# Three seams of a fused attention and feed-forward kernel: where the last stores are waited for, how the last block leaves, and when the row bias is added

## The chip, the cores and the metric

One core of one Trainium2 chip. A NeuronCore has five engines that run their own instruction streams and meet at semaphores: TensorE (PE in the profile; PEld is its weight load), VectorE (DVE), ScalarE (ACT), GpSimd (POOL) and SyncE (SP, which here only issues DMAs). The metric is device time in microseconds (us) for one execution.

## The reference

The input x is 4 sequences of 2048 rows of 256 numbers, in float32. Four layers follow each other, each added to x:

```python
x = x + attention(layernorm(x), W_q, W_k, W_v, W_o, b_o)     # causal, 16 heads of 16
x = x + ffn(layernorm(x), ...)
x = x + mix(layernorm(x), time_decay, Wk, Wv, Wr, Wo)        # a decaying sum along the sequence, gated
x = x + ffn(layernorm(x), ...)

def ffn(x):
    h = butterfly(x @ W_exp + b_exp, up_weights)             # 256 -> 1024, ten linear stages
    h = gelu(h + up_bias)
    h = butterfly(h, down_weights)
    return h @ W_con + b_con + down_bias                     # 1024 -> 256
```

## The kernel before

The rows are worked on in 16 blocks of 512 rows (4 per sequence); a block lies in on-chip memory (SBUF) as 128 partitions x 4 row groups x 256 columns. The program has four phases, each in its own `nc.Block()`: at the end of a phase all five engines meet at a barrier, so a phase starts only when the last of them has arrived.

1. `consts_phase` folds the butterfly stages into two dense matrices.
2. `project_phase` normalises the 16 blocks, makes Q, K and V, splits each Q and K into a rounded high part and a rest (`part`, tiles `a_parts`), and stores the parts to DRAM with 4 DMAs of 512 KB a block. After its last store, SP waits until all of them have landed (L617), and only then arrives at the barrier.
3. `attention_phase` works through 16 units (a sequence and four heads each). For each unit it first takes the row maxima ("peaks": PE products into `p_peak`, which DVE reduces to `part_max`), then the scores, their exponentials on ACT and the product with V. The first unit's 46 leading peak steps stand at the front of the phase with nothing beside them. Their operands (`q_op`, `k_op` of unit 0) were loaded during phase 2. SP starts the phase with two DMAs that write rows of ones into `k_op` of unit 1, POOL with two memsets of `v_op` and a copy. `k_op` of unit 1 and `v_op` lie partly where `part` lay.
4. `block_passes` walks the 16 blocks twice. Pass one (t = 0 to 15) is the attention's output product and the first feed-forward layer, pass two (t = 16 to 31) the mix layer and the second feed-forward layer.

The engines of phase 4 are written as pipelines one block apart. In the `body` of block t, PE runs the up product of t (L1593, `d_h`), the layer product of t+1, the down product of t for three of the four row groups (L1605, `d_y`, 72 matmuls), then the turn (transpose) of the normalised rows of t+1 (`turns_b`, L1547, `d_turn<-ident,d_xn`), then the last row group of the down product (24 matmuls). Meanwhile DVE's `front` makes `x_mid` of t+1, its statistics, and, after POOL has made the inverse standard deviation (`rstd`, L1295), the normalised rows `d_xn` in four instructions (L1332). The turn waits for these.

POOL's `body` of block t is: normalise the attention sums of t+1 and add the first row bias to the rows (pass one only, L1702 and L1708), or in pass two the inverse deviation of the mix layer's normalisation; then the inverse deviation of t; then `x_bias = x_mid + row_bias` in four instructions (L1312). `x_bias` is read only by `back`, where DVE adds the down product to it and so makes the block's output in place (L1431), a block later.

The last block has nothing after it: PE makes all 96 down matmuls, signals `y_ready` once, DVE adds in two halves, signals `x_ready` once, and SP stores the block with one DMA of 512 KB (L1281).

## Time and profile before

| | |
|---|---|
| median of 3 runs | 2817.57 us (2812.14 to 2818.63) |
| the profiled execution, its own time | 2828.78 us |
| its span, first to last instruction | 2827.1 us |
| PE busy | 91% of the span, 18392 matmuls |
| DVE / ACT / POOL busy | 76% / 61% / 20% |
| mean granted PE clock | 0.957 of full |

The profiled execution took 11.2 us longer than the median of the runs, and 1.7 us of its time lie outside its span. Phase 3 begins at about 248 us and phase 4 at about 1838 us of the span. In the rows below "PEclk" is the clock granted to PE as a share of full speed (0.5 is 1.2 GHz, 1.0 is 2.4 GHz); a bracket such as [0.66 <-DVE d_xn L1332] says how long the engine sat idle before the row and what ended it.

### The profile page before, as it was taken

Reading aid. Unit: us, or ns where it says so; the run is one execution under the profiler, and the core shown is the slowest. Engines: PE = TensorE matmul, PEld = TensorE weight load, DVE = VectorE, ACT = ScalarE, POOL = GpSimd, SP = SyncE. Lnnn points to the kernel's source line nnn. Section 1 sums busy time; section 2 is a strip of 40 time slices with the busy share of each in tenths; the row PEclk is TensorE's granted clock in tenths of the full one; section 3 lists DMA queues with packets and bytes.
Section 4 is the critical chain, followed back from the end, with each engine's and each line's share of the span. In section 5 each row is a group of like instructions: output and inputs, shape, how many; then the busy total and the mean of one; then the engine's idle time right before and its main releaser. Section 6 shows DMA issues by size and latency. Waiting matters only on the chain. (4 is left out here: it accounts for less than half of the span.)

```text
span 2827.1 us, 49380 instructions
## 1 busy us (share of the span) xinstructions
PE 2578.2 (91%) x18392; PEld 1594.7 (56%) x18392; DVE 2148.1 (76%) x3086; ACT 1713.1 (61%) x3167; POOL 566.0 (20%) x1208
## 2 busy tenths in 40 slices
PE   3797899999999999999999999869999999999998
PEld 2675333333333333333333333259999988888887
DVE  6666889888988998899889987046555677777774
ACT  4342577777777777777777777534444444444443
POOL 0211111111121112111211121133233221111120
PEclk7897799999999999999999999679999999999999
DMA  6593320333023203220322021321111000000000
GB/s 157 193 295 140 54 58 11 62 58 56 12 62 58 56 13 62 58 55 13 62 58 56 13 62 34 104 96 46 39 37 46 16 1 16 23 16 16 16 16 23
DMA packets 116428, 160.39 MB, mean 57 GB/s; under 512 B 42139, under 2 KB 75678, under 8 KB 110046
## 3 DMA queue, kind: packets, MB, share of 16 engines
q1 hardware_dynamic: 102734, 152.73, 21.4%
q10 hardware_dynamic: 13456, 4.50, 0.8%
q8 instruction: 148, 2.42, 0.4%
q14 instruction: 90, 0.74, 0.1%
HBM read 94.14 MB, written 61.34 MB: 55 GB/s over the span
## 5 line engine op out<-in xcount | busy, mean ns | idle before, releaser
L1041 ACT ACTIVATE prob<-p_score 128x512 f32<-128x512 f32 x2176 | 1141.9, 602 | 420.1 <-PE p_score L1065 417.7
L993 DVE TENSOR_REDUCE part_max<-p_peak 128x2 f32<-128x1024 f32 x896 | 1062.8, 1217 | 124.3 <-PE p_peak L1098 119.2
L1065 PE MATMUL p_score<-q_op,k_op 50*128 50x512 f32 (+3 forms) x2560 | 862.0, 424 | 66.0 <-DVE part_max L993 27.2
L1098 PE MATMUL p_peak<-k_op,q_op 48*128 48x512 f32 (+3 forms) x2560 | 864.8, 438 | 13.0 <-DVE part_max L993 11.4
L1065 PEld LDWEIGHTS p_score<-q_op,k_op 50*128 50x128 f32 x2560 | 406.9, 189 | 588.9 <-DVE part_max L993 314.6
L1121 PE MATMUL p_out<-prob,v_op 128*32 128x512 f32 (+3 forms) x5120 | 605.7, 555 | 22.5 <-ACT o_t L1047 22.5
L1098 PEld LDWEIGHTS p_peak<-k_op,q_op 48*128 48x128 f32 x2560 | 399.4, 192 | 28.7 <-DVE part_max L993 24.1
L1605 PE MATMUL d_y<-down_half,d_hidden 128*128 128x256 f32 x3072 | 383.6, 285 | 2.6 <-DVE d_hidden L1386 2.6
L1593 PE MATMUL d_h<-d_x_t,up_half 128*128 128x512 f32 x1536 | 371.4, 399 | 11.6 <-DVE d_x_t L1381 5.9
L1605 PEld LDWEIGHTS d_y<-down_half,d_hidden 128*128 128x128 f32 x3072 | 372.6, 190 | 4.0 <-DVE d_hidden L1386 3.1
L1593 PEld LDWEIGHTS d_h<-d_x_t,up_half 128*128 128x128 f32 x1536 | 286.4, 189 | 85.2 <-ACT d_gelu L1500 12.2
L950 POOL TENSOR_SCALAR_AFFINE_SELECT prob<-prob 128x256 f32<-128x256 f32 (+1 forms) x448 | 191.5, 442 | 562.6 <-ACT prob L1041 562.6
L1481 ACT ACTIVATE d_x_t<-d_turn 128x512 fp32r<-128x512 f32 x64 | 34.8, 596 | 383.3 <-PE d_turn L1547 383.3
L1386 DVE TENSOR_TENSOR d_hidden<-d_gelu,d_hidden 128x512 fp32r<-128x512 f32 x256 | 170.6, 687 | 106.1 <-ACT d_hidden L1504 106.1
L1500 ACT ACTIVATE d_gelu<-d_h,hidden_bias 128x512 f32<-128x512 f32 x256 | 174.6, 688 | 96.8 <-PE d_h L1593 96.6
L1121 PEld LDWEIGHTS p_out<-prob,v_op 128*32 128x32 f32 x5120 | 108.8, 109 | 200.9 <-issue 92.9
L996 DVE TENSOR_REDUCE part_max<-p_peak 128x8 f32<-128x1024 f32 x128 | 153.4, 1219 | 25.0 <-PE p_peak L1098 24.6
L968 POOL TENSOR_SCALAR big<-neg_max 128x16 f32<-128x16 f32 x64 | 16.3, 254 | 705.7 <-DVE neg_max L1010 705.7
L1504 ACT ACTIVATE d_hidden<-d_gelu 128x512 fp32r<-128x512 f32 x256 | 156.1, 622 | 0.0
L1293 POOL TENSOR_SCALAR d_var_eps<-d_mean_var 128x4 f32<-128x4 f32 x48 | 15.4, 321 | 680.9 <-DVE d_mean_var L1325 680.9
L1332 DVE TENSOR_SCALAR d_xn<-d_x_mid,d_mean_var,d_rstd 128x256 f32<-128x256 f32 x128 | 96.9, 816 | 59.1 <-issue 57.5
L1089 PE MATMUL p_peak<-above,pick 64*128 64x256 bf16 (+1 forms) x1280 | 115.1, 258 | 21.9 <-DVE part_max L993 14.0
(123 smaller groups left out, 2137.8 us busy)
## 6 DMA issues: line engine op xcount, KB each, us to landing
q_op<-q_parts SPq DMA_DIRECT2D x96, 256.0 KB, 6.4
k_op<-k_parts SPq DMA_DIRECT2D x96, 256.0 KB, 6.6
q_parts<-a_parts SPq DMA_DIRECT2D x32, 512.0 KB, 4.0
k_parts<-a_parts SPq DMA_DIRECT2D x32, 512.0 KB, 5.8
ctx<-o_t SPq DMA_DIRECT2D x64, 256.0 KB, 3.7
x_early<-in_L_attn_a_x SPq DMA_DIRECT2D x16, 512.0 KB, 6.4
num<-ctx SPq DMA_DIRECT2D x64, 128.0 KB
inv_rows<-inv SPq DMA_DIRECT2D x64, 128.0 KB
```

The lines of the kernel that those rows point to most:

```text
L950: ins = pool.affine_select(out=part, in_=part, compare_op=ALU.is_ge, fill=0.0, base=0, pattern=[[0, part.shape[1]], [1, P]], channel_multi ...
L993: dve.tensor_reduce(part_max[:, g, 2 * p:2 * p + 2, at], tile, AX.X, ALU.max)\
L996: dve.tensor_reduce(part_max[:, g, 2 * p:2 * p + 2, SLOTS - 1:SLOTS + 3], tile.rearrange("p b (x w) -> p b x w", w=P), AX.X, ALU.max)\
L1041: act.activation(prob[:, i % ST.PBUF, par, :], p_s[:, ST.place(z, s, par)], ACT.Exp, scale=SCALE)\
L1065: return pe.matmul(out[:, at:at + n], k_op[z][half(par, ROWS), p, kb * P:(kb + 1) * P], q_op[z][half(par, ROWS), p, q0:q0 + n], start=True ...
L1098: return pe.matmul(bank[:, at:at + n], q_op[y][half(par, PROD), p, q0:q0 + P], k_op[y][half(par, PROD), p, key:key + n], start=start, stop ...
L1121: return pe.matmul(p_o[32 * h:32 * h + 2 * HD, q0:q0 + n], v_op[y][:, kb, h, :], prob[:, slot, h % 2, at:at + n], start=start, stop=stop, ...
L1386: dve.tensor_tensor(hidden[1][:, m], gelu[:, m % RAW], hidden[0][:, m], ALU.subtract)\
L1500: act.activation(gelu[:, m % RAW], p_h[:, m % 2], ACT.Gelu, bias=k.hidden_bias[:, m:m + 1]).then_inc(gelu_done, 1)
L1504: act.activation(hidden[0][:, m - 1], gelu[:, (m - 1) % RAW], ACT.Copy).then_inc(h_high, 1)
L1593: ins = pe.matmul(p_h[:, m % 2], k.up_half[l][:, c, m * P:(m + 1) * P], x_t[r][:, c], start=(c == 0 and l + r == 0), stop=(c == CT - 1 and ...
L1605: ins = pe.matmul(p_y[:, a], hidden[l][:, m, a * P:(a + 1) * P], k.down_half[r][:, m], start=(m == 0 and l + r == 0), stop=(m == HT - 1 an ...
```

## The change

It has three parts. First, the semaphores of the parts' stores move out of phase 2, SP no longer waits for them before the barrier, and in phase 3 SP and POOL each wait for them before they write where `part` lay. Second, POOL's `x_bias` of block t waits until DVE's normalisation of block t is done. Third, in the last block the down product is issued as two halves that each signal `y_ready`, DVE adds each half when it is there and signals `x_ready` for each, and SP stores two halves of 256 KB.

```diff
@@ project_phase
-        stored = [sem(f"a_stored{i}") for i in range(2)]
+        stored = k.parts_stored
...
             store(BATCH - 1, BPS - 1)
-            for z in range(2):
-                sp.wait_ge(stored[z], 16 * 2 * CT * NBLK // 2)
@@ attention_phase
+        def parts_out(eng):
+
+            for z in range(2):
+                eng.wait_ge(k.parts_stored[z], 16 * 2 * CT * NBLK // 2)
+
         @block.sync
         def _(sp):
+            parts_out(sp)
             ones_rows(k, sp, 1)
...
         @block.gpsimd
         def _(pool):
+            parts_out(pool)
             for z in range(2):
                 pool.memset(v_op[z][:, :, :, HD:2 * HD], 1.0).then_inc(ones_made, 1)
@@ block_passes: store, POOL body, back, down, PE body
-                sp.dma_start(out_tiles[t], resident(t)).then_inc(stored[z], 16)
+                if (b, j) != LAST:
+                    sp.dma_start(out_tiles[t], resident(t)).then_inc(stored[z], 16)
+                    return
+                for i in range(2):
+                    if i:
+                        wait(sp, x_ready, along(first, b, j) + 2)
+                        apart(sp)
+                    sp.dma_start(out_tiles[t][:, 2 * i:2 * i + 2], resident(t)[:, 2 * i:2 * i + 2])\
+                        .then_inc(stored[z], 16)
...
                 wait(pool, x_ready, t - 1)
+                wait(pool, xn_done[1], t + 1)
                 for a in range(TT):
                     ins = pool.tensor_tensor(x_bias[:, z, a], x_mid[:, z, a], k.row_bias[:, 1], ALU.add)
...
+                last = (first, b, j) == (False, *LAST)
                 for a in range(2):
+                    if last and a:
+                        wait(dve, y_ready, t + 2)
                     ins = dve.tensor_tensor(out[:, 2 * a:2 * a + 2], p_y[:, 2 * a:2 * a + 2],
                                             x_bias[:, z, 2 * a:2 * a + 2], ALU.add)
+                    if last and not a:
+                        ins.then_inc(x_ready, 1)
                 ins.then_inc(x_ready, 1)
...
-                if hi == TT:
+                if hi == TT or (lo, hi) == (0, TT // 2):
                     ins.then_inc(y_ready, 1)
...
                 else:
-                    down(first, b, j, 0, TT)
+                    down(first, b, j, 0, TT // 2)
+                    down(first, b, j, TT // 2, TT)
```

**SP at the first seam.** SP's stream around the barrier between phases 2 and 3, before (a_stored0 and a_stored1 count the landed stores; the second branch is the start of phase 3):

```order
L583 DMA q_parts<-a_parts 128x2x512
L583 DMA k_parts<-a_parts 128x2x512 x2
L525 UNCONDITIONAL_BRANCH [waits a_stored1,a_stored0]
L870 UNCONDITIONAL_BRANCH [waits barrier_Pool_Activation_PE_DVE_SP_release]
L803 DMA k_op_54<-ones 2x8x512 x2
L908 DMA q_op_51<-shift_turned 2x4x128 [waits b_turn_done]
L908 DMA q_op_51<-shift_turned 2x4x128 x3
```

and now:

```order
L583 DMA q_parts<-a_parts 128x2x512
L583 DMA k_parts<-a_parts 128x2x512 x2
L525 UNCONDITIONAL_BRANCH
L873 UNCONDITIONAL_BRANCH [waits barrier_Pool_Activation_PE_DVE_SP_release]
L801 DMA k_op_54<-ones 2x8x512 [waits a_stored1,a_stored0]
L801 DMA k_op_54<-ones 2x8x512
L912 DMA q_op_51<-shift_turned 2x4x128 [waits b_turn_done]
```

The wait for the stores has moved from the branch that ends phase 2 to the first DMA of phase 3, behind the barrier.

**POOL in phase 4.** POOL's stream from the start of phase 4, before (the two rows of d_var_eps and d_rstd are one inverse deviation):

```order
L1293 TENSOR_SCALAR d_var_eps<-d_mean_var 128x4 [waits d_stats_done1]
L1295 TENSOR_TENSOR d_rstd<-d_var_eps,minus_half 128x4 [waits d_eps_added1]
L1702 TENSOR_TENSOR num<-num,inv_rows 128x1024 [waits sums_loaded1,inverse_loaded]
L1708 TENSOR_TENSOR x_all<-x_all,row_bias 128x256 x4
L1312 TENSOR_TENSOR d_x_bias<-d_x_mid,row_bias 128x256 x4
L1702 TENSOR_TENSOR num<-num,inv_rows 128x1024 [waits sums_loaded0,inverse_loaded]
L1708 TENSOR_TENSOR x_all<-x_all,row_bias 128x256 x4
L1293 TENSOR_SCALAR d_var_eps<-d_mean_var 128x4 [waits d_stats_done1]
L1295 TENSOR_TENSOR d_rstd<-d_var_eps,minus_half 128x4 [waits d_eps_added1]
L1312 TENSOR_TENSOR d_x_bias<-d_x_mid,row_bias 128x256 x4
```

and now, the last six of these:

```order
L1722 TENSOR_TENSOR num<-num,inv_rows 128x1024 [waits sums_loaded0,inverse_loaded]
L1728 TENSOR_TENSOR x_all<-x_all,row_bias 128x256 x4
L1306 TENSOR_SCALAR d_var_eps<-d_mean_var 128x4 [waits d_stats_done1]
L1308 TENSOR_TENSOR d_rstd<-d_var_eps,minus_half 128x4 [waits d_eps_added1]
L1326 TENSOR_TENSOR d_x_bias<-d_x_mid,row_bias 128x256 [waits d_xn_done1]
L1326 TENSOR_TENSOR d_x_bias<-d_x_mid,row_bias 128x256 x3
```

The order of the instructions is the same; the first of the four adds has a wait for d_xn_done1, which counts DVE's normalisations, so the adds can no longer start beside them.

**DVE and SP at the end.** DVE's last rows before:

```order
L1431 TENSOR_TENSOR x_all<-d_y,d_x_bias 128x512 [waits d_bias_done,d_y_ready]
L1431 TENSOR_TENSOR x_all<-d_y,d_x_bias 128x512
L1386 TENSOR_TENSOR d_hidden_28029<-d_gelu,d_hidden_28028 128x512 [waits d_h_high] x8
L1431 TENSOR_TENSOR x_all<-d_y,d_x_bias 128x512 [waits d_bias_done,d_y_ready]
L1431 TENSOR_TENSOR x_all<-d_y,d_x_bias 128x512
```

and now, with SP's last rows after them:

```order
L1448 TENSOR_TENSOR x_all<-d_y,d_x_bias 128x512 [waits d_bias_done,d_y_ready]
L1448 TENSOR_TENSOR x_all<-d_y,d_x_bias 128x512
L1400 TENSOR_TENSOR d_hidden_28031<-d_gelu,d_hidden_28030 128x512 [waits d_h_high] x8
L1448 TENSOR_TENSOR x_all<-d_y,d_x_bias 128x512 [waits d_bias_done,d_y_ready]
L1448 TENSOR_TENSOR x_all<-d_y,d_x_bias 128x512 [waits d_y_ready]
...
L1287 DMA out<-x_all 128x4x256 [waits d_x_ready] x15
L1293 DMA out<-x_all 128x2x256 [waits d_x_ready] x2
L1168 UNCONDITIONAL_BRANCH [waits d_stored1,d_stored0]
```

The second of the last two adds has its own wait for y_ready, and the sixteenth store has become two of half the size.

## Rows read from the trace of the kernel before

**Rows 1.** The page, part 1: busy time of each engine over the span.

```profile
PE 2578.2 (91%) x18392; PEld 1594.7 (56%) x18392; DVE 2148.1 (76%) x3086; ACT 1713.1 (61%) x3167; POOL 566.0 (20%) x1208
```

**Rows 2.** Waits of PE, 1900 to 2828 us: total us, times, longest.

```profile
PE d_turn L1547 <- DVE d_xn L1332: 11.4, 17, 0.8
```

**Rows 3.** Timeline of the last pipelined block: start us, us, engine, line, op.

```profile
2787.16 2.95 POOL L1312 TENSOR_TENSOR d_x_bias<-d_x_mid,row_bias 128x256 f32<-128x256 f32 x4
2787.28 2.98 DVE L1332 TENSOR_SCALAR d_xn<-d_x_mid,d_mean_var,d_rstd 128x256 f32<-128x256 f32 x4 [1.61 <-issue]
...
2790.32 1.09 PE L1547 MATMUL d_turn<-ident,d_xn 128*128 128x128 f32 x8 [0.66 <-DVE d_xn L1332]
...
2792.08 1.29 DVE L1381 TENSOR_TENSOR d_x_t<-d_turn,d_x_t 128x512 fp32r<-128x512 f32 x2 [1.82 <-ACT d_x_t L1481]
...
2794.09 11.36 PE L1593 MATMUL d_h<-d_x_t,up_half 128*128 128x512 f32 x48
```

**Rows 4.** Timeline of DVE, 2310 to 2340 us: a normalisation with POOL idle.

```profile
2319.21 1.38 DVE L1332 TENSOR_SCALAR d_mix_rows<-x_all,d_mean_var,d_rstd 128x256 f32<-128x256 f32 x4 [0.39 <-issue]
```

**Rows 5.** Timeline of a block of pass one, 2050 to 2082 us.

```profile
2051.83 3.00 DVE L1332 TENSOR_SCALAR d_xn<-d_x_mid,d_mean_var,d_rstd 128x256 f32<-128x256 f32 x4 [1.61 <-issue]
...
2055.29 2.39 POOL L1702 TENSOR_TENSOR num<-num,inv_rows 128x1024 f32<-128x1024 f32 x1 [0.60 <-issue]
...
2057.02 1.29 DVE L1381 TENSOR_TENSOR d_x_t<-d_turn,d_x_t 128x512 fp32r<-128x512 f32 x2 [2.19 <-ACT d_x_t L1481]
...
2076.72 0.23 POOL L1293 TENSOR_SCALAR d_var_eps<-d_mean_var 128x4 f32<-128x4 f32 x1 [16.25 <-DVE d_mean_var L1325]
```

**Rows 6.** Timeline of PE, 2789.3 to 2790.5 us: before a turn that waits.

```profile
2789.02 0.64 PE L1605 MATMUL d_y<-down_half,d_hidden 128*128 128x256 f32 x4
```

**Rows 7.** Timeline of PE, 2081.3 to 2081.8 us: a turn that does not wait.

```profile
2081.06 0.76 PE L1605 MATMUL d_y<-down_half,d_hidden 128*128 128x256 f32 x5
2081.65 0.38 PE L1547 MATMUL d_turn<-ident,d_xn 128*128 128x128 f32 x2
```

**Rows 8.** Timeline of the second block of pass one, 1855 to 1905 us.

```profile
1892.42 2.94 DVE L1332 TENSOR_SCALAR d_xn<-d_x_mid,d_mean_var,d_rstd 128x256 f32<-128x256 f32 x4 [8.96 <-issue]
...
1895.41 1.97 PE L1547 MATMUL d_turn<-ident,d_xn 128*128 128x128 f32 x8 [6.71 <-DVE d_xn L1332]
```

**Rows 9.** Timeline of the first seam, 222 to 276 us.

```profile
242.01 2.16 SPq L583 DMA_DIRECT2D k_parts<-a_parts  x2
242.44 1.21 ACT L745 ACTIVATE v_all<-a_v 128x256 f32<-128x256 f32 x4 [2.15 <-PE a_v L784]
...
248.52 0.39 PE L1089 MATMUL p_peak<-above,pick 64*128 64x128 bf16 x4 [6.11 <-PEq L525]
```

**Rows 10.** Waits of SP: total us, times, longest us.

```profile
SPq L617 <- DMA k_parts<-a_parts: 3.8, 1, 3.8
```

**Rows 11.** Windows: stretch, busy us by engine, PEclk, DMA share, GB/s.

```profile
247.00:248.00 1.00, 0.00 (x0) 0.00 (x0) 0.00 (x0) 0.00 (x0) 0.00 (x0) 0.70 0.53 191
260.00:280.00 20.00, 13.71 (x60) 6.06 (x58) 19.75 (x26) 0.00 (x0) 1.24 (x6) 0.50 0.00 1
300.00:320.00 20.00, 16.95 (x90) 7.74 (x92) 16.71 (x19) 10.59 (x20) 3.94 (x8) 0.61 0.61 94
```

**Rows 12.** Timeline of the last block: the last product and its adds.

```profile
2808.07 14.36 PE L1605 MATMUL d_y<-down_half,d_hidden 128*128 128x256 f32 x96 [2.62 <-DVE d_hidden L1386]
2822.47 1.29 DVE L1431 TENSOR_TENSOR x_all<-d_y,d_x_bias 128x512 f32<-128x512 f32 x2 [14.45 <-PE d_y L1605]
```

**Rows 13.** The DMA view: transfers, size of each, median us to landing.

```profile
out<-x_all SPq DMA_DIRECT2D x16, 512.0 KB, 2.8
...
down_matrix_dram<-down_matrix SPq DMA_DIRECT2D x4, 256.0 KB, 2.4
```

**Rows 14.** Timeline of ACT, 1750 to 1835 us: exponentials of the last unit.

```profile
1760.53 2.07 ACT L1041 ACTIVATE prob<-p_score 128x512 f32<-128x512 f32 x4 [0.54 <-PE p_score L1065]
...
1805.13 2.08 ACT L1041 ACTIVATE prob<-p_score 128x512 f32<-128x512 f32 x4 [1.99 <-PE p_score L1065]
```

More of the change, by code:

```diff
@@ L1285, in _ @@
             for z in range(2):
-                sp.wait_ge(stored[z], 16 * NBLK // 2)
+                sp.wait_ge(stored[z], 16 * (NBLK // 2 + z))
         @block.gpsimd
@@ L1727, in shared_semaphores @@
     k.x_second = sem("x_second")
+    k.parts_stored = [sem(f"a_stored{i}") for i in range(2)]
 def hybrid_block(nc, w):
```

## Prediction, made before the changed kernel was run

> **What bounds the kernel now.** I read the page first: PE is busy for 2578.2 of the 2827.1 us and no other engine comes near it [rows 1]. So an edit is worth what it takes out of PE's idle time, or out of the two ends where PE has nothing to do. The second view is the list of waits on PE over phase 4. One wait there stands in most blocks of pass two: the turn of the normalised rows waits for DVE's normalisation, 17 times, 11.4 us in all [rows 2]. The third view is the timeline around one such wait. The reader is to see that POOL's bias adds start at 2787.16 and DVE's normalisation at 2787.28, that both take about 3 us side by side, and that PE's turn starts at 2790.32 after 0.66 us idle [rows 3]. The same four-instruction operation on the same shapes takes 1.38 us where POOL is idle [rows 4]. The last views are the seam in front of attention and the last block [rows 9, 12].
>
> **The change, part by part.**
>
> *The row bias behind the normalisation.* Nothing is added but a wait. The four adds of a block start when the normalisation ends, about 1.5 us later than now, and the normalisation should take 1.38 in place of 2.98 us, 1.60 less [rows 3, 4]. How much of that is PE's? The idle time is counted from a modelled end of the last matmul, so I take starts. Before a waiting turn the fourth matmul of a piece of 0.64 us ends at 2789.66; with 0.28 us for a single one it started at about 2789.38, and the turn came at 2790.32, 0.94 later [rows 3, 6]. Without a wait the last of five started at 2081.82 - 0.28 = 2081.54 and the turn at 2081.65, 0.11 later [rows 7]. The wait thus costs 0.83 us, and 1.60 less removes it with 0.77 to spare. 17 x 0.83 = 14.1 us. The lower end is the listed idle time, 11.4 [rows 2]; as the normalisation has room to spare, I take 14.1. In the other blocks of pass one the turn does not wait [rows 7], and a faster normalisation is worth nothing, with one exception: the second block of pass one, where PE stands idle for 6.71 us and the normalisation of 2.94 us is the last link before the turn [rows 8]. There the gain is 2.94 - 1.38, about 1.5 us (0 if another link behind it, such as the attention sums of the next block, takes its place; 1.6 at most). The very first normalisation of phase 4 runs beside other POOL work that is not moved, so it stays.
>
> What is queued behind the new wait: in pass one POOL's normalisation of the sums for the next block and the first row bias, in pass two the next inverse deviation. All of it slides by some 1.5 us. POOL then stands idle for 16.25 us before the next inverse deviation [rows 5], which covers that ten times. The reader of the adds' result is DVE's final add, a block later.
>
> Does the later work of POOL slow another DVE instruction? DVE's next one is the low half of the turned rows, 1.29 us at 2792.08 without POOL beside it [rows 3], and also 1.29 at 2057.02 with POOL's 2.39 us multiplication beside it since 2055.29 [rows 5]. It reads PSUM and one SBUF tile; I cost it at nothing. The Trainium skill, GPSIMD Engine Reference, section Specifications, says that GpSimd and VectorE share their SBUF interfaces and contend when the DVE instruction runs in a two-port mode or has two SBUF inputs. By that rule the normalisation is slowed and the turned rows' subtraction is not, as the rows show; it speaks against the change only if the moved adds reached DVE's subtractions of the hidden rows, which have two SBUF inputs. They don't: started at about 2788.7 they end by 2791.7, and the next up product starts only at 2794.09 [rows 3], so no hidden row exists yet.
>
> *The first seam.* SP's last store is issued by 242.01 + 2.16 = 244.17; ACT's last copy ends at 243.65, and PE has been idle since 248.52 - 6.11 = 242.41 [rows 9]. SP then waits 3.8 us for the stores to land [rows 10], and PE starts 0.55 us after that wait. Without it SP arrives at 244.17, still the last, and PE starts at about 244.7: 3.8 us earlier. What moves behind the barrier is hidden: POOL's memsets and copy, and SP's two DMAs, are first needed by the score stage, which in this trace comes after 300 us [rows 11]; a wait that ends at 248 costs nothing there. Everything in attention starts with PE's first peak products, so all of it should shift by 3.8. The lower bound is 0, if some engine arrived late; these rows show none. Instructions of the barrier stay the same.
>
> *The last block.* The product itself stays, 96 matmuls [rows 12]. The first half's add and store lie beside the second half's 48 matmuls. After the last matmul one add remains of the two that take 1.29, so 0.65 goes. The last store is 256 KB in place of 512: 2.8 us to landing for the block's store, 2.4 for the nearest 256 KB store from SBUF to DRAM [rows 13], so 0.4 less; half of 2.8, or 1.4, is the most it could be. I take 1.0 for the end, bounds 0.6 and 2.0. The Trainium skill, DMA: Bandwidth & Descriptors, section on the two cost components, gives a fixed part of about 2.0 us and bytes over 436 GB/s; by it alone the half store would save 0.6 and the end would be worth 1.2 instead of 1.0. Ahead of the last product PE waits as before.
>
> **Sum.** 14.1 + 1.5 + 3.8 + 1.0 = 20.4 us (15.8 to 21.5 with all the lower or upper bounds, the seam's zero kept for a rival). The profiled execution took 2828.78 us, so it would become 2808.4. It was 11.2 us above the median of the runs, 2817.57; against that median the forecast is **2797.2 us**, 0.7% faster. A measurement of this kernel can tell about 0.3%, 8.5 us, from no change.
>
> Where the 11.2 us may come from matters for the range. At the end of attention a group of four exponentials takes 2.07 + 0.54 = 2.61 us in one place and 2.08 + 1.99 = 4.07 in another [rows 14], 1.46 us apart, with ACT waiting for PE; the last product takes 14.36 us where 96 starts at the 0.12 us spacing of rows 7 take 11.5 [rows 7, 12]. Both look like stretches at the 1.2 GHz level. When they fall can differ by a few groups, so I allow 7 us either way around any case.
>
> **The rivals.**
>
> *The clock stays up after the seam.* The grant falls inside 247 to 248 us, with PE idle since 242.41, and then stays at 0.50 (1.2 GHz) through 260 to 280 and is 0.61 over 300 to 320 [rows 9, 11]. PE would now be back at 244.7, before that fall. The Trainium skill, TensorE: Matmul & The Clock Gate, Part 1, says that an idle engine is throttled and activity releases it, and by that rule alone the shorter pause could keep 2.4 GHz. Against it: with PE at work for 13.71 of 20 us the grant stayed low, and DVE is busy for 19.75 of those 20 [rows 11], so a faster PE gains nothing there. Only the score stage behind it could, at most 3 or 4 groups of 1.46: 5 us, 2792. Chance 0.07.
>
> *POOL is not what slows the normalisation.* Then the wait buys nothing, 15.6 us drop out, and the time is 2812.8. For it: both engines start on the same signal, so a slow start could be common to both. Against: 1.38 and 2.98 for the same work. Chance 0.05.
>
> *The seam gives nothing,* because the barrier or the first peaks wait for something the trace hides: 2801. Chance 0.03.
>
> *POOL's queue becomes the bound (slower).* The adds end 1.5 us later; were POOL without slack, each of 31 blocks would lengthen by that, 46 us: 2843. It decides as soon as POOL's idle time before the next inverse deviation is below 1.5; it is 16.25 [rows 5]. Chance 0.02.
>
> *The contention moves to the turned rows (slower).* If the subtraction of 1.29 us stretched as the normalisation does, by 2.98 / 1.38, it would take 2.8; it now ends 0.7 us before the up product starts [rows 3], so PE would lose 0.8 in 31 blocks, 24 us: 2821. It decides from 0.66 us a block. Rows 5 speak against it. Chance 0.03.
>
> *Nothing is worth anything:* 2817. Chance 0.02.
>
> **How the numbers follow.** The forecast has 0.78. Its own range is 2790 to 2804. The range 2789 to 2807 takes in the warm seam and the dead seam and most of the luck in the clock. Below 2809.1 lie the forecast, the warm and the dead seam: 0.88, less 0.03 for bad luck, so 0.85 faster; 0.11 the same; 0.04 slower.
>
> **What would show it.** In the changed kernel's trace the normalisation of a block takes about 1.4 us with POOL's adds starting at its end; the 17 waits of the turn are gone from PE's list; SP's wait of 3.8 us at the end of the projection is gone, with PE's gap there about 2.3 us; after the last matmul one add of 0.65 us stands. I would be wrong if the normalisation stayed near 3 us, if PE's list showed a new wait in each block of pass two in place of the old one, or if the end of attention spent much more time at 1.2 GHz than now.

## The result, and the profile after

The changed kernel takes **2792.57 us** in the median (2784.49 to 2798.09 in five runs), against 2814.86 us (2808.08 to 2823.30 in six runs) for the kernel before; three of those six are the runs shown ahead of the prediction. The ratio is 0.9915, with a 95% interval of 0.9890 to 0.9941: 0.85% faster, or 22.3 us between the medians. The forecast was 2797.2, with a range of 2789 to 2807. A sixth run of the changed kernel took 11512 us, for a reason that nothing here shows; it is left out.

The profiled execution took 2789.61 us, with a span of 2787.8. The page, part 1:

```profile
PE 2552.5 (92%) x18392; PEld 1586.9 (57%) x18392; DVE 2098.7 (75%) x3086; ACT 1712.9 (61%) x3167; POOL 560.8 (20%) x1208
```

Against [rows 1] DVE is busy 49 us less, for the same 3086 instructions. 31 normalisations that are 1.6 us shorter make just that. The waits of PE from 1850 us to the end (total us, times, longest), all of them:

```profile
PE d_h L1612 <- ACT d_gelu L1519: 5.7, 15, 0.4
PE d_turn L1566 <- DVE d_xn L1346: 5.3, 1, 5.3
PE d_y L1624 <- DVE d_hidden L1400: 2.6, 1, 2.6
```

Only one wait of a turn for the normalisation is left in that stretch, that of the second block; the 17 of [rows 2] are gone. The timeline of the last pipelined block and of the end of the kernel (start us, us, engine, line, op, idle time before and what ended it):

```profile
2752.95 1.38 DVE L1346 TENSOR_SCALAR d_xn<-d_x_mid,d_mean_var,d_rstd 128x256 f32<-128x256 f32 x4 [1.61 <-issue]
2754.48 2.80 POOL L1326 TENSOR_TENSOR d_x_bias<-d_x_mid,row_bias 128x256 f32<-128x256 f32 x4 [1.62 <-DVE d_xn L1346]
...
2755.16 1.04 PE L1566 MATMUL d_turn<-ident,d_xn 128*128 128x128 f32 x8
...
2756.87 1.29 DVE L1395 TENSOR_TENSOR d_x_t<-d_turn,d_x_t 128x512 fp32r<-128x512 f32 x2 [2.53 <-ACT d_x_t L1500]
...
2772.86 11.62 PE L1624 MATMUL d_y<-down_half,d_hidden 128*128 128x256 f32 x96 [2.62 <-DVE d_hidden L1400]
2778.83 0.69 DVE L1448 TENSOR_TENSOR x_all<-d_y,d_x_bias 128x512 f32<-128x512 f32 x1 [6.03 <-PE d_y L1624]
2779.60 6.05 SPq L1293 DMA_DIRECT2D out<-x_all  x2
2784.51 0.69 DVE L1448 TENSOR_TENSOR x_all<-d_y,d_x_bias 128x512 f32<-128x512 f32 x1 [4.98 <-PE d_y L1624]
```

The normalisation takes 1.38 us where it took 2.98 [rows 3], POOL's adds start 0.15 us after its end, the turn no longer waits, and the subtraction of the turned rows still takes 1.29 us, though POOL is at work beside its first 0.4 us. At the end one add of 0.69 us stands after the last matmul. The DMA view (transfers, size, median us to landing):

```profile
out<-x_all SPq DMA_DIRECT2D x15, 512.0 KB, 2.8
out<-x_all SPq DMA_DIRECT2D x2, 256.0 KB, 2.1
```

The seam in front of attention, first in the timeline of 222 to 262 us, then SP's list of waits:

```profile
243.49 2.18 SPq L583 DMA_DIRECT2D k_parts<-a_parts  x2
243.92 1.21 ACT L743 ACTIVATE v_all<-a_v 128x256 f32<-128x256 f32 x4 [2.15 <-PE a_v L782]
...
246.12 0.29 PE L1094 MATMUL p_peak<-above,pick 64*128 64x128 bf16 x4 [2.24 <-PEq L525]
```

```profile
SPq L871 <- DMA k_parts<-a_parts: 4.3, 1, 4.3
```

PE comes back 0.45 us after SP issued its last store (243.49 + 2.18 = 245.67), after a gap of 2.24 us in place of 6.11 [rows 9]. SP's wait now stands in phase 3, where PE's peak products need nothing from it.

**Which part of the span changed.** The profiled executions are 39.3 us apart in span, far more than the medians. I cut each span at four instructions: PE's gap at the seam, from PE's first product of attention to its first of phase 4, from there to the end of PE's last matmul, and from there to the end of the span.

| kernel (profiled execution) | gap at seam | attention | phase 4 | end |
|---|---|---|---|---|
| before | 6.11 | 1593.0 | 980.9 | 4.6 |
| after | 2.24 | 1575.6 | 962.8 | 3.3 |
| difference | 3.9 | 17.4 | 18.1 | 1.3 |

The columns add up to 40.7; the stretch ahead of the gap is 1.5 us longer in the changed kernel's profile (PE's last product there ends at 243.9 us, against 242.4), and in the profiles below that end lies anywhere from 240.7 to 243.9 us.

The 17.4 us in attention belong to no edit. 13.9 of them lie in the exponentials of the last unit; up to there the profiles of all kernels but `warm_lead` need 1468 to 1475 us from PE's first product of attention. In the last unit a group of four exponentials takes 2.61 us while PE has 2.4 GHz, and 4.07 at 1.2 GHz [rows 14]. Windows of the two kernels there (busy us by engine, then the granted clock); first the kernel before:

```profile
1780.00:1790.00 10.00, 9.10 (x44) 2.32 (x37) 0.00 (x0) 6.49 (x13) 0.00 (x0) 0.66 0.95 312
...
1800.00:1810.00 10.00, 9.22 (x32) 2.62 (x28) 0.00 (x0) 4.96 (x10) 0.00 (x0) 0.50 0.00 0
1810.00:1820.00 10.00, 9.48 (x33) 2.30 (x33) 0.00 (x0) 5.42 (x11) 0.00 (x0) 0.50 0.01 2
```

and the changed one:

```profile
1780.00:1790.00 10.00, 8.19 (x48) 2.38 (x48) 0.25 (x1) 8.22 (x16) 0.00 (x0) 1.00 0.58 199
1790.00:1800.00 10.00, 8.18 (x48) 2.40 (x48) 0.00 (x0) 7.97 (x16) 0.00 (x0) 1.00 0.00 0
1800.00:1810.00 10.00, 8.69 (x56) 3.33 (x56) 0.00 (x0) 7.47 (x15) 3.12 (x8) 0.93 0.01 2
```

At the lower level ACT gets 10 or 11 exponentials in 10 us, at the upper one 16. Worked out from the granted clock in windows of 10 us from 1700 us to where attention ends (1840 us before, 1820 us after), the stretches at 1.2 GHz add up to 57 us before and 15 after, in kernels whose code is the same there. At 1.46 us a group of 4.07, an estimate, 42 us more of them cost 15 us. So one profile against another says 39, and the change is worth what the other three columns and the medians say: 22 or 23.

### The profile page after: what moved, and what is told of

Same layout as the page of the kernel before. It is cut to its first block and busy times, and to the rows that moved or that the text cites. A ratio compares the mean times of both kernels' runs of the same rounds, so it can differ in the third digit from the quotient of the medians.

```text
span 2787.8 us, 49412 instructions
## 1 busy us (share of the span) xinstructions
PE 2552.5 (92%) x18392; PEld 1586.9 (57%) x18392; DVE 2098.7 (75%) x3086; ACT 1712.9 (61%) x3167; POOL 560.8 (20%) x1208
## 5 line engine op out<-in xcount | busy, mean ns | idle before, releaser
L1070 PE MATMUL p_score<-q_op,k_op 50*128 50x512 f32 (+3 forms) x2560 | 853.4, 419 | 67.8 <-DVE part_max L998 27.2
L1126 PE MATMUL p_out<-prob,v_op 128*32 128x512 f32 (+3 forms) x5120 | 595.8, 547 | 22.9 <-ACT o_t L1052 22.9
L1612 PE MATMUL d_h<-d_x_t,up_half 128*128 128x512 f32 x1536 | 371.4, 399 | 11.6 <-DVE d_x_t L1395 5.9
L1094 PEld LDWEIGHTS p_peak<-above,pick 64*128 64x128 bf16 x1280 | 37.7, 95 | 168.6 <-DVE part_max L998 96.7
```

Of the source, the lines that this page charges most:

```text
L1070: return pe.matmul(out[:, at:at + n], k_op[z][half(par, ROWS), p, kb * P:(kb + 1) * P], q_op[z][half(par, ROWS), p, q0:q0 + n], start=True ...
L1126: return pe.matmul(p_o[32 * h:32 * h + 2 * HD, q0:q0 + n], v_op[y][:, kb, h, :], prob[:, slot, h % 2, at:at + n], start=start, stop=stop, ...
L1612: ins = pe.matmul(p_h[:, m % 2], k.up_half[l][:, c, m * P:(m + 1) * P], x_t[r][:, c], start=(c == 0 and l + r == 0), stop=(c == CT - 1 and ...
```

## Experiments

Three questions: which of the three edits is worth what; does the slow normalisation come from POOL; and does the clock at the two places where it falls belong to the change.

### The edits one by one: `bias_only`, `seam_only`, `tail_only`

Each is the kernel before with one part of the change alone.

```diff
bias_only:
                 wait(pool, x_ready, t - 1)
+                wait(pool, xn_done[1], t + 1)
seam_only:  a_stored0/1 waited for by SP and POOL at the start of phase 3, not by SP at the end of phase 2
tail_only:  the last block in two halves (PE, DVE, SP)
```

> Only the row bias behind the normalisation, the rest as before. My theory (POOL's adds slow DVE's normalisation from 1.38 to 2.98 us): 14.1 us from 17 waits and 1.5 us from the second block of pass one, 15.6 us or 0.55% faster, ratio 0.9945; the waits of the turn on the normalisation leave PE's list except for one of about 5.3 us. Rival (both are slow for a common reason and the moved adds only trade places): ratio 1.000, normalisation near 3 us. The listed idle time alone (11.4 us) would give 0.9955.

> Only the stores of the parts waited for inside attention, the rest as before. My theory: 3.8 us, ratio 0.9987, too little for the median to show clearly, so the profile decides: PE idle 2.3 us at the seam in place of 6.1, and the clock back at 1.2 GHz within a few us in spite of the shorter pause. Rival (the clock stays up): 5 us more, ratio 0.997, and PEclk near 1.0 from 250 to 300 us. Rival (another wait takes its place): PE idle still near 6 us.

> Only the last block in halves, the rest as before. My theory: 1.0 us, ratio 0.9996, not to be told from no change in the median; in the profile the time from the end of the last product to the end of the span falls from 4.7 us to 3.7 or less. Rival (the half store lands no sooner): 4.0 us.

Measured, beside one median of 2816.32 us (29 runs, 2806.23 to 2837.13) of the kernel before:

| kernel | median (runs) | ratio, 95% | gap | attention | phase 4 | end |
|---|---|---|---|---|---|---|
| bias_only | 2799.49 (12) | 0.9946, 0.9921 to 0.9971 | 6.12 | 1607.0 | 963.1 | 4.6 |
| seam_only | 2823.62 (12) | 1.0015, 0.9984 to 1.0046 | 2.22 | 1599.6 | 980.5 | 4.6 |
| tail_only | 2816.60 (10) | 0.9997, 0.9968 to 1.0025 | 6.11 | 1586.1 | 979.8 | 3.3 |

`bias_only` holds most of the gain. Its phase 4 is 17.8 us shorter than the kernel before's, and all its 17 waits are gone. (1.2 of the 17.8 is no work of the edit: the last product took 13.14 us in this profile and 14.36 in the kernel before's.) `tail_only` shortens its own column by 1.3 us, which the medians cannot show.

`seam_only` is a miss. Its gap is 3.9 us shorter as expected, but its median is 7 us above the kernel before's instead of 4 below. Six of its twelve runs lie at 2806 to 2816, and six at 2831 to 2839. The profiled one is of the upper kind, 2831.14, and its windows say where the time is:

```profile
1740.00:1750.00 10.00, 8.40 (x68) 3.34 (x64) 4.39 (x10) 7.57 (x15) 1.24 (x6) 1.00 0.18 60
1750.00:1760.00 10.00, 9.48 (x33) 2.22 (x33) 0.00 (x0) 5.44 (x11) 0.00 (x0) 0.50 0.48 155
...
1810.00:1820.00 10.00, 9.48 (x31) 2.47 (x27) 0.00 (x0) 4.48 (x9) 0.00 (x0) 0.50 0.01 2
```

The clock falls at 1750 us, within the last unit, and stays at 1.2 GHz to its end: 87 us in windows up to 1840 us, against 57 in the kernel before. So a gain of 3.9 at the seam can vanish in what the clock does 1500 us later. `before_warm`, `warm_end` and `no_seam_warm`, below, take that clock out of the comparison.

### Is it POOL? `no_adds`

The kernel before, but POOL doesn't make `x_bias` at all. The kernel leaves the second row bias out: DVE's final add takes `x_mid` in its place.

```diff
-                for a in range(TT):
-                    ins = pool.tensor_tensor(x_bias[:, z, a], x_mid[:, z, a], k.row_bias[:, 1], ALU.add)
-                ins.then_inc(bias_done, 1)
+                pool.nop(nofuse=True).then_inc(bias_done, 1)
...
-                                            x_bias[:, z, 2 * a:2 * a + 2], ALU.add)
+                                            x_mid[:, z, 2 * a:2 * a + 2], ALU.add)
```

> The kernel before, with the second row bias left out altogether: POOL makes no adds, and the block's output is made from x_mid. If POOL's adds are what slows the normalisation, it takes 1.38 us and the time is that of bias_only, 15.6 us under before, ratio 0.9945; anything that no_adds gains beyond bias_only is what the moved adds still cost in their new place (theory: 0). If the adds are not the cause: normalisation near 3 us and ratio 1.000.

2795.06 us (6 runs), ratio 0.9911 (0.9880 to 0.9942). The normalisation of its last pipelined block:

```profile
2774.28 1.38 DVE L1330 TENSOR_SCALAR d_xn<-d_x_mid,d_mean_var,d_rstd 128x256 f32<-128x256 f32 x4 [1.60 <-issue]
```

Its phase 4 takes 961.8 us, against 980.9 before and 963.1 in `bias_only`. With the adds gone the waits are gone, as they are with the adds moved; and from the third block on the up products start as far apart in both kernels (26.32 us in pass one, 31.86 in pass two), so the moved adds cost nothing there. The 4.4 us between the two medians are within their scatter. The rival that POOL does not slow the normalisation falls.

### How far can the adds slide? `adds_at_turned`, `adds_at_hidden`

The changed kernel, with POOL's adds held back until ACT has copied the first turned rows, or until the first hidden row of the block exists.

```diff
-                wait(pool, xn_done[1], t + 1)
+                wait(pool, copied_b, CT * t + 1)        # adds_at_turned
+                wait(pool, h_high, HT * t + 1)          # adds_at_hidden
```

> The changed kernel with POOL's adds made to wait for ACT's first copy of the turned rows, so that they lie beside DVE's subtraction of the turned rows (PSUM and one SBUF tile). Theory (that subtraction is not slowed, by rows 5): it stays at 1.29 us for two, the passes stay within 1 us of the changed kernel's 962.8, ratio of the changed kernel's own, 0.9915. Rival (contention moves with the adds): 2.8 us for two, 24 us over 31 blocks, ratio 1.000 or so.

> The changed kernel with POOL's adds made to wait for the first hidden tile of their own block, so that they lie beside DVE's subtractions of the hidden rows, which read two SBUF tiles. Theory (these contend): each subtraction beside them takes over 0.69 us or the adds take over 2.80 us for four; PE feels it only if a hidden row is late, which has 3 us or more of slack before the down product, so the passes grow by 0 to 3 us. Rival (no contention between two tensor-tensor operations): 0.69 and 2.80 as they are, nothing changes.

`adds_at_turned`: 2793.89 us (4 runs), ratio 0.9926 (0.9897 to 0.9954), phase 4 962.1 us against 962.8 in the changed kernel. Its last pipelined block:

```profile
2763.00 1.29 DVE L1395 TENSOR_TENSOR d_x_t<-d_turn,d_x_t 128x512 fp32r<-128x512 f32 x2 [2.54 <-ACT d_x_t L1500]
2763.11 2.83 POOL L1326 TENSOR_TENSOR d_x_bias<-d_x_mid,row_bias 128x256 f32<-128x256 f32 x4 [4.12 <-ACT d_x_t L1500]
```

The subtraction reads PSUM and one SBUF tile, and takes 1.29 us with the adds exactly beside it. The rival that the contention would move to the turned rows is dead, and not only out of reach.

`adds_at_hidden`: **2844.72 us** (4 runs), ratio 1.0115 (1.0088 to 1.0143). No theory had foreseen the size. Phase 4 grows by 57 us, in pass one, where most up products start 31.0 us apart and not 26.32. Its timeline there:

```profile
2200.53 4.18 POOL L1326 TENSOR_TENSOR d_x_bias<-d_x_mid,row_bias 128x256 f32<-128x256 f32 x4 [13.61 <-ACT d_hidden L1523]
...
2204.03 4.04 DVE L1388 TENSOR_TENSOR d_a_low<-num,d_a_t 128x512 fp32r<-128x512 f32 x2
2204.68 2.85 POOL L1722 TENSOR_TENSOR num<-num,inv_rows 128x1024 f32<-128x1024 f32 x1
...
2207.49 4.61 POOL L1728 TENSOR_TENSOR x_all<-x_all,row_bias 128x256 f32<-128x256 f32 x4
2208.00 5.25 DVE L1400 TENSOR_TENSOR d_hidden<-d_gelu,d_hidden 128x512 fp32r<-128x512 f32 x5
...
2213.31 10.31 PE L1624 MATMUL d_y<-down_half,d_hidden 128*128 128x256 f32 x72 [2.04 <-DVE d_hidden L1400]
```

The same subtraction and the same 72 matmuls in the changed kernel's pass one:

```profile
1888.68 1.29 DVE L1388 TENSOR_TENSOR d_a_low<-num,d_a_t 128x512 fp32r<-128x512 f32 x2
...
1947.76 8.70 PE L1624 MATMUL d_y<-down_half,d_hidden 128*128 128x256 f32 x72
```

Here POOL's adds, and the multiplication and the first row bias queued behind them, all slide onto DVE instructions with two SBUF inputs. Both sides stretch: DVE's two subtractions to 4.04 us, POOL's adds from 2.80 to 4.18. PE then waits 2.04 us for the hidden rows, and its list names that wait 15 times with 29.4 us in all; its 72 matmuls take 10.31 us where they take 8.7 in the changed kernel. The matmuls are longer because the clock fell behind the wait:

```profile
2214.00:2217.00 3.00, 3.00 (x16) 3.00 (x16) 2.23 (x9) 0.00 (x0) 0.36 (x2) 0.50 0.26 100
```

The one block of pass one in which the grant stayed up took 29.45 us. So of the 4.7 us a block some 1.5 are PE's clock, and most of the rest is what PE waited for.

The expectation had costed the four adds alone. What stands behind them in POOL's queue slides with them, and cost more: in pass two, where neither the multiplication nor the first row bias is queued, the adds lie beside the hidden rows as well, and the blocks stay 31.86 us apart as in the changed kernel.

This is the case that the Trainium skill names in GPSIMD Engine Reference, section Specifications: GpSimd and VectorE contend when the VectorE instruction has two SBUF inputs. By that rule the trace agrees, with 4.04 us here; that section gives no size. The normalisation has one SBUF tile as its input, so it would have to fall under the section's other case, a two-port mode; in which mode it runs no run here shows, only that POOL's adds slow it.

### Is the fall of the clock at the seam the change's to win? `warm_lead`

In the changed kernel PE is back 3.9 us sooner, and its clock still falls. Windows of the changed kernel:

```profile
247.00:248.00 1.00, 0.12 (x2) 0.00 (x0) 1.00 (x2) 0.00 (x0) 0.00 (x0) 1.00 1.01 381
248.00:249.00 1.00, 0.68 (x8) 0.42 (x8) 1.00 (x1) 0.00 (x0) 0.00 (x0) 0.90 1.01 373
249.00:250.00 1.00, 0.84 (x8) 0.68 (x8) 1.00 (x2) 0.00 (x0) 0.00 (x0) 0.50 0.05 18
260.00:280.00 20.00, 14.09 (x62) 6.11 (x60) 19.79 (x23) 0.00 (x0) 1.24 (x6) 0.50 0.01 2
```

`warm_lead` is the changed kernel with one 128x512 bf16 matmul, into a free PSUM bank, in each leading step:

```diff
                     peak_bank(v, y, j, 0).then_inc(peak_ready, 1)
+                if u == 0 and s < -1:
+                    pe.matmul(p_s[:, s % ST.RING], pick[:, 0], above[:].rearrange("p a b c -> p (a b c)"),
+                              start=True, stop=True, skip_group_check=True)
```

> The changed kernel with one extra PE matmul of 128 by 512 in each of the 45 leading peak steps, into a bank of p_score that is written afresh later; it changes no result. Theory: DVE's reduction of 1.18 us a step bounds this stretch, so the extra matmul fits in PE's idle time at 2.4 GHz; if it holds the clock, the first score groups after 300 us gain up to 5 us. Rival (the clock falls all the same): PE needs 0.80 + 0.43 us a step, just over DVE's 1.18, and the stretch gets 2 to 3 us longer.

2797.72 us (6 runs), ratio 0.9944 (0.9925 to 0.9963). The rival was right in kind: PE is busy all the time and the full clock is not granted. Its size was not: the first exponential comes 62.45 us after PE's first product of attention in place of 56.38, so the stretch grew by 6.1 us and not by 2 to 3.

```profile
260.00:280.00 20.00, 19.90 (x73) 7.17 (x71) 18.45 (x21) 0.00 (x0) 1.24 (x6) 0.50 0.01 2
280.00:300.00 20.00, 20.00 (x71) 7.24 (x71) 18.21 (x17) 0.00 (x0) 0.82 (x4) 0.50 0.00 0
```

DVE, which sets the pace there, falls from 19.79 to 18.45 us of 20: the extra matmuls at 1.2 GHz now hold it up.

The shorter pause did leave a little beyond its 3.9 us. The changed kernel's first two peak steps still ran at the full clock, and its first exponential comes 0.4 us sooner after PE's first product (56.38 us, against 56.82 in the kernel before). Over the kernels with the seam's part, `warm_lead` apart, it is 56.36 to 56.77, and 56.82 to 56.84 in those without.

### The end of attention with the clock held: `warm_end`, `before_warm`, `no_seam_warm`, `warm_slot2`, `warm_slot1`

`warm_end` is the changed kernel with one such matmul in each step of the last unit's end; `before_warm` is the kernel before with the same, and `no_seam_warm` is `warm_end` with the seam's part undone. `warm_slot2` and `warm_slot1` put two and one between the score products of every second step, where PE has some slack.

```diff
warm_end:
+                if u == UNITS - 1 and N - ST.LEAD + 1 <= s < N:
+                    if s == N - ST.LEAD + 1:
+                        pe.wait_ge(peak_taken, N * UNITS)
+                    pe.matmul(p_m[:, s % 4], pick[:, 0], above[:].rearrange("p a b c -> p (a b c)"),
+                              start=True, stop=True, skip_group_check=True)
warm_slot2 (warm_slot1 with range(1)), ahead of the score products of a step:
+                if u == UNITS - 1 and N - ST.LEAD + 1 <= s < N and ST.tiles[s][2] == 1:
+                    pe.wait_ge(peak_taken, N * UNITS)
+                    for i in range(2):
+                        pe.matmul(p_m[:, (s + i) % 4], pick[:, 0], ...)
```

> The changed kernel with one extra PE matmul of 128 rows by 512 columns (into a bank of p_peak that nothing reads any more) in each of the last 45 steps of the last attention unit; it changes no result. Theory (the scatter of this kernel, 2784 to 2798 us here and 2806 to 2837 for the kernel before, comes from stretches at 1.2 GHz at the end of attention, where each group of four exponentials takes 4.07 in place of 2.61 us): if the extra work holds the clock at 2.4 GHz, attention gets shorter than the 1575.6 us of the changed kernel's profile, to about 1565, the time falls by 5 to 15 us and the spread of the runs to under 5 us. Rival (the extra matmul, 0.22 us at 2.4 GHz, stands on the path of each step): slower by up to 45 x 0.22 = 10 us. Rival (the clock falls all the same): slower by up to 45 x 0.43 = 19 us.

> The kernel before with the extra matmuls of warm_end, so that its clock at the end of attention no longer scatters. Theory (the change is worth a fixed amount, read from the profiles as 3.9 at the seam, 1.3 at the end and about 16.5 in the passes): 21.5 us above warm_end's 2791.8, so 2813.5, with a spread under 6 us. Rival (part of the measured 22 us was a luckier clock in the runs of the changed kernel): 2806 to 2810.

> The changed kernel without its first part (the stores are waited for before the barrier again), with the extra matmuls of warm_end. seam_only came out at 1.0015 of before where 0.9987 was expected. Theory (that was the clock at the end of attention, and the seam is worth its 3.9 us): 3.9 us above warm_end, 2795.7. Rival (the earlier start is lost later in attention): within 1 us of 2791.8.

> The changed kernel with the same number of extra matmuls as warm_end, but two at a time in the place where PE waits 0.45 us for ACT to free a bank. Theory: 0.43 us of extra work fits into the 0.45, a group takes 2.61 in place of warm_end's 2.93 us, 22 groups give 7 us, 2785, and the spread stays under 6 us. Rival (the bank is freed before the extra work ends): 2.9 us a group and 2792.

> As warm_slot2 with one extra matmul in the place of two. If half the extra work still holds the clock at 2.4 GHz: 2.61 us a group, about 2785 and a small spread. If it doesn't, groups of 4.07 us come back and the runs scatter as those of the changed kernel, 2784 to 2798.

| kernel | median (lowest to highest; runs) | ratio, 95% |
|---|---|---|
| warm_end | 2791.81 (2790.68 to 2794.95; 6) | 0.9924, 0.9907 to 0.9941 |
| before_warm | 2815.14 (2809.72 to 2820.66; 12) | 0.9980, 0.9957 to 1.0003 |
| no_seam_warm | 2796.78 (2793.42 to 2798.84; 6) | 0.9918, 0.9888 to 0.9948 |
| warm_slot2 | 2789.57 (2787.18 to 2794.01; 6) | 0.9895, 0.9865 to 0.9925 |
| warm_slot1 | 2787.24 (2785.55 to 2808.46; 6) | 0.9899, 0.9863 to 0.9935 |

The kernel before stood at 2814.58 (11 runs) beside `warm_end` and at 2820.62 (17 runs) beside the other four, which is within the scatter of that kernel. So a difference between `warm_end` and one of the other four is a difference between two sets of runs: in microseconds and in ratios it can come out differently. ACT's exponentials at the same place, in `warm_end`:

```profile
1787.30 2.06 ACT L1046 ACTIVATE prob<-p_score 128x512 f32<-128x512 f32 x4 [0.87 <-PE p_score L1070]
```

in `warm_slot2`:

```profile
1785.78 2.06 ACT L1046 ACTIVATE prob<-p_score 128x512 f32<-128x512 f32 x4 [0.55 <-PE p_score L1070]
```

and in the profiled execution of `warm_slot1`, the one that took 2808.46 us:

```profile
1787.16 2.29 ACT L1046 ACTIVATE prob<-p_score 128x512 f32<-128x512 f32 x4 [1.99 <-PE p_score L1070]
```

A group costs 2.93 us in `warm_end`, 0.32 more than with a granted clock and no extra work, but it does so all along. The gain expected of it did not come: attention takes 1581.9 us where about 1565 was expected, and the median is 0.8 us below the changed kernel's and not 5 to 15, since the extra matmuls cost about what the held clock gives back. The steadiness did come. Its six runs lie within 4.3 us of each other, where the changed kernel's lie within 13.6. The twelve runs of `before_warm` lie within 10.9 us, not within the 6 expected, against 28 to 34 for the kernel before. So most of the scatter comes from the clock at the end of attention, and some has another source that these runs don't show. Two matmuls in the slack cost 0.01 us a group, and the granted clock in the profile is 1.00 in every window of 10 us from 1700 to 1810. Attention takes 1574.6 us there, the 7 us less than `warm_end` that were expected; the medians are 2.2 apart (2789.57, where 2785 was expected) and the spread is 6.8. One is not enough every time: in its profiled run the clock fell at about 1776 us and a group then took 4.27.

Cut like the others, phase 4 takes 981.5 us in `before_warm` and 963.9 in `warm_end`. With the end of attention held alike on both sides, the change is worth 2815.14 - 2791.81 = 23.3 us between the medians of two sets of runs. Within one set, the row bias and the last block alone are worth 2815.14 - 2796.78 = 18.4 us (`before_warm` against `no_seam_warm`); with the 3.9 us of the gap that is 22.3.

For the seam alone the medians of two sets give 2796.78 - 2791.81 = 5.0 us, but the ratios, 0.9918 without the seam's part and 0.9924 with it, give nothing, so the medians don't settle it. The profiles do for that pair of executions: the gaps are 6.12 and 2.21 us, attention takes 1581.9 us in both, phase 4 963.6 and 963.9, and the spans are 2796.1 and 2792.4. There the seam's gain reaches the end of the kernel.

**A version that may beat both.** `warm_slot2` is 1.05% below the kernel before (0.9895, 0.9865 to 0.9925) and the changed kernel 0.85% below it (0.9890 to 0.9941). That it beats the kernel before is shown. The intervals of the two overlap, so that it beats the changed kernel is suggested by the 3.0 us between the medians and the narrower spread, and not shown. Its highest run, 2794.01, is below the changed kernel's highest of 2798.09.

## Why the prediction came out right

**The row bias behind the normalisation** (forecast 14.1, and 1.5 for the second block). Right in mechanism, and about 1 us small in size. `bias_only` and the pair `before_warm` and `warm_end` give 17.8 and 17.6 us for phase 4, but those columns also take in what the clock did. The size can be read without modelled ends, from the starts of two up products in pass two. Before:

```profile
2336.44 3.04 PE L1593 MATMUL d_h<-d_x_t,up_half 128*128 128x512 f32 x12
...
2369.16 3.04 PE L1593 MATMUL d_h<-d_x_t,up_half 128*128 128x512 f32 x12
```

and after:

```profile
2345.50 3.04 PE L1612 MATMUL d_h<-d_x_t,up_half 128*128 128x512 f32 x12
...
2377.35 3.04 PE L1612 MATMUL d_h<-d_x_t,up_half 128*128 128x512 f32 x12
```

Over 13 periods of the one and 12 of the other that is 32.75 against 31.86 us: 0.89 a block where I had worked out 0.83, so 15.1 for the 17. From the start of the up product of the fifteenth block of pass one to that of the last block, over these 17 waits, it is 550.5 to 550.8 us in all four profiles without POOL's new wait (`before`, `seam_only`, `tail_only`, `before_warm`) and 535.5 to 535.6 in all seven with it. My 0.83 rested on where the last matmuls before the turn start; the period of a block that waits less that of one that doesn't would have been the better pair of rows, and only the changed kernel shows the second in pass two. Pass one goes on every 26.32 us in both, so the claim that nothing is won there holds.

The second block of pass one is the term with the widest spread. DVE's link shrank from 2.94 to 1.38 us as forecast, and PE's wait from 6.71 [rows 8] to 5.28:

```profile
1873.25 1.38 DVE L1346 TENSOR_SCALAR d_xn<-d_x_mid,d_mean_var,d_rstd 128x256 f32<-128x256 f32 x4 [9.11 <-issue]
...
1874.69 1.97 PE L1566 MATMUL d_turn<-ident,d_xn 128*128 128x128 f32 x8 [5.28 <-DVE d_xn L1346]
1876.31 4.90 PE L1624 MATMUL d_y<-down_half,d_hidden 128*128 128x256 f32 x24
```

But the 24 matmuls behind it ran at 1.2 GHz for longer, 4.90 us in place of 4.17, so from the start of the first up product to that of the second it is 37.62 us before and 37.09 after, 0.5 us won. In `bias_only` it is 35.71, so 1.9 won; in `before_warm` 38.47 and in `warm_end` 36.09, so 2.4. Over the same four profiles without POOL's new wait it lies between 37.6 and 38.5, over the seven with it between 35.7 and 37.1; the means are 1.6 apart, against the 1.5 forecast. With 15.1 the pair's 2.4 makes 17.5, against its 17.6. What is left of the 18.1 in the table above is the last product: 11.62 us in this execution, 14.36 in the kernel before's [rows 12]. It is 11.6 in `warm_lead` and `warm_slot1` too, and 12.9 to 13.2 in the other ten, so this is the clock and not the change.

**The seam** (forecast 3.8): 3.9 in all kernels that carry it. PE's gap was to be about 2.3 and is 2.24. That it arrives at the end is shown by the profiles of `no_seam_warm` and `warm_end`, and by no median: `seam_only` came out 7 us the other way.

**The last block** (forecast 1.0, measured 1.3 in the end column and in `tail_only`). This term was too small by a third of itself. The add gave 0.6 of it as worked out, and the store 0.7 and not 0.4, for it landed in 2.1 us, not in the 2.4 of another 256 KB store that I had taken as nearest. The Trainium skill, DMA: Bandwidth & Descriptors, section on the two cost components, would have given 0.6 for the store, nearer to the measured 0.7. Its formula is a fit for DMAs that GpSimd issues, and this store is issued by SP.

**The sum.** 15.1 + 1.6 + 3.9 + 1.3 = 21.9 us, against 20.4 forecast and 22.3 between the medians. The forecast of 2797.2 is 4.6 us above the measured 2792.57: 1.5 from the terms, and 2.7 because it started from 2817.57, the median of the first three runs, where six runs give 2814.86. The second is the luck of the draw and says nothing about the change.

**The rivals.** *The clock stays up after the seam* fell: the pause was shorter, and the grant fell all the same between 248 and 249 us, with PE back since 246.12. The Trainium skill, TensorE: Matmul & The Clock Gate, Part 1, says that activity releases the throttle; in `warm_lead`, with PE busy for 39.90 of 40 us (ends of matmuls modelled) and the granted clock at 0.50 all the while, the trace does not agree, and the measurement decides. The row against it, DVE at 19.75 of 20 us [rows 11], said rightly that little is to be had there: 0.4 us, from the first steps. *POOL is not what slows the normalisation* is refuted by `no_adds`. *The contention moves to the turned rows* is refuted by `adds_at_turned`. *POOL's queue becomes the bound* did not happen with the adds 1.5 us later; it did in pass one of `adds_at_hidden`, where the adds start 4.35 us after the up product in place of 5.67 ahead of it, by way of DVE, at 31.0 - 26.32 = 4.7 us a block. What decided there was not POOL's idle time before the next inverse deviation, but which DVE instructions its work came to lie beside.

**The clock's luck** was put at 7 us either way. For the median of several runs that held; single runs of one kernel (`tail_only`) lie up to 36 us apart. The profile of the kernel before, whose 11.2 us over the median I took off as luck, was itself such a run, with 13.9 us more in its last unit than the changed kernel's.

**Open.** `seam_only` took over 2830 us in 6 of 12 runs, which by its profile is the long stretch at 1.2 GHz. The kernel before did so in 3 of the 29 runs beside it, and in 7 of 57 over all three sets. That speaks against pure chance; but the changed kernel, `adds_at_turned` and `warm_lead`, which begin attention as early, show no run of that kind in 15 (none above 2802 us), and `bias_only`, which doesn't, has the stretch in its profile. Whether a shift of 3.9 us makes it more likely these runs don't settle. What ends such a stretch is not known either.

## What to carry to other kernels

An operation that takes twice as long in some places as in others, at the same shape, may have a neighbour that slows it: look for what the other engine does at that moment, and move that behind it if its result is needed late. Before moving it, write down what is queued behind it and beside which instructions each of these will lie. Here the VectorE instructions with two SBUF inputs stretched, and the normalisation with one SBUF tile and two columns; the subtraction of a PSUM and an SBUF tile did not.

A barrier should wait only for what the next phase needs at once; a store's landing can be waited for by whoever overwrites its source.

Where the runs of a kernel scatter by more than the change is worth, cut the profiles at fixed instructions and compare piece by piece, or hold the clock alike in both kernels before comparing times.

## What was not expected of the hardware

- Two extra bf16 matmuls of 128x512 for each four exponentials, 0.61 us of PE's time by the rows below, made the stretch not slower but steadier, since PE kept 2.4 GHz; a group took 2.62 us with them and 2.61 without them at the same clock. The timeline of PE in `warm_slot2`:

```profile
1756.96 0.61 PE L1157 MATMUL p_peak<-above,pick 128*128 128x512 bf16 x2
...
1757.91 1.06 PE L1126 MATMUL p_out<-prob,v_op 128*32 128x512 f32 x8
```

- A busy PE is not always granted 2.4 GHz: in `warm_lead` it stayed at 1.2 GHz through 40 us in which PE was idle for 0.10 us (ends of matmuls modelled). At the end of attention the clock fell while PE was busy for 8 to 9 of each 10 us.
- POOL and DVE both lose when they meet in two-input work: 4 adds of 128x256 took 4.18 us and not 2.80, and two DVE subtractions 4.04 and not 1.29. The normalisation, with one SBUF tile as input, took 2.98 beside the adds and not 1.38. Beside a DVE instruction that reads PSUM and one SBUF tile neither loses, in `adds_at_turned`: 2.83 and 1.29.
